# Laying the mask under local attention scores in eight column-tiled products instead of two

## What was changed

The product of 64 rows by 128 columns for each bank becomes four products of 64 rows by 32 columns, one for each window, with the same 512 moving columns each. The order is by window and then by bank. The score products, which have the form 64 rows by 32 columns already, are as before. One semaphore increment (`s_mo`), which nothing waits for, stands between the two waits and the first mask product.

```diff
-            s_vo, s_po = sem("windows_open"), sem("values_open")
+            s_vo, s_po, s_mo = sem("windows_open"), sem("values_open"), sem("masks_open")
...
                         if back:
                             pe.wait_ge(s_qte, n)
                             pe.wait_ge(s_kte, n)
-                            for a in range(2):
-                                r = slice(a * DH, a * DH + DH)
-                                pe.matmul(banks(S_BANK[a]), selb[r, :], winb[r, 0 if t else 1, :].unsqueeze(1).to_broadcast([DH, H // 2, 2 * WIN]),
-                                          start=True, stop=False)
+                            pe.sem_inc(s_mo, 1)
+                            for w in range(NW):
+                                for a in range(2):
+                                    r = slice(a * DH, a * DH + DH)
+                                    pe.matmul(banks(S_BANK[a])[WIN * w:WIN * w + WIN], selb[r, WIN * w:WIN * w + WIN],
+                                              winb[r, 0 if t else 1, :].unsqueeze(1).to_broadcast([DH, H // 2, 2 * WIN]), start=True, stop=False)
                             for i in range(H // 2):
                                 for a in range(2):
```

## What the kernel has to compute

```python
def local_attention(q, k, v):
    ...
    mask = (it < jb) | (it > jb + w) | (jb == -1)
    sim = jnp.einsum('bhwie,bhwje->bhwij', bq, bk2) * QK_SCALE
    sim = jnp.where(mask, -jnp.finfo(sim.dtype).max, sim)
    attn = jax.nn.softmax(sim, -1)
    out = jnp.einsum('bhwij,bhwje->bhwie', attn, bv2)
    return out.reshape(b, h, n, d)
...
for i in range(DEPTH):                     # DEPTH = 6
    x = attn_layer(shift_tokens(x), Wqkv[i], q_scale[i], k_scale[i], Wo[i]) + x
    x = ffn_layer(shift_tokens(x), ln_g[i], ln_b[i], W1[i], b1[i], W2[i], b2[i]) + x
```

## The kernel as it stood

| | before |
|---|---|
| time, median of 3 runs (lowest to highest) | 4335.94 us (4330.21 to 4338.74) |
| span of the profiled execution | 4346.0 us |
| TensorE matmul (PE) busy | 4065.5 us, 94% |
| TensorE weight load (PEld) busy | 2656.7 us, 61% |
| VectorE (DVE) busy | 3341.4 us, 77% |
| ScalarE (ACT) busy | 2354.6 us, 54% |
| GpSimd (POOL) busy | 2609.8 us, 60% |

### Profiler output for the unedited kernel

The page is one execution under the profiler, slowest core; times in us unless marked ns, Lnnn a source line. Parts: engine busy times, 40 slices in busy tenths (PEclk is TensorE's granted clock), DMA queues, the critical chain, the costliest instruction groups (busy, mean ns, idle before and its releaser), DMA issues. The chain is left out here.

```text
span 4346.0 us, 164404 instructions
## 1 busy us (share of the span) xinstructions
PE 4065.5 (94%) x68429; PEld 2656.7 (61%) x68429; DVE 3341.4 (77%) x5657; ACT 2354.6 (54%) x3362; POOL 2609.8 (60%) x3605
## 2 busy tenths in 40 slices
PE   4988999979998999999999999999899998999998
PEld 2554333347676677765677666777667676677765
DVE  7785988858877787877878767887778887787876
ACT  3664777745555455554555545555445555455553
POOL 5452111067775478772787737777457785478771
PEclk9998999989999999999999999999999999999999
DMA  2222111133232132321323313332123322132321
GB/s 76 84 81 66 55 52 57 35 80 85 77 80 68 43 80 76 81 70 43 79 77 82 78 31 82 77 83 77 51 60 82 80 78 70 44 81 74 82 69 40
DMA packets 218147, 300.55 MB, mean 69 GB/s; under 512 B 44337, under 2 KB 112049, under 8 KB 216625
## 3 DMA queue, kind: packets, MB, share of 16 engines
q1 hardware_dynamic: 217520, 290.63, 24.9%
HBM read 60.29 MB, written 14.68 MB: 17 GB/s over the span
## 5 line engine op out<-in xcount | busy, mean ns | idle before, releaser
L1586 ACT ACTIVATE ls_r<-PS 128x1024 f32<-128x1024 f32 x192 | 196.5, 1023 | 771.5 <-PE PS L1416 745.1
L1713 DVE TENSOR_TENSOR ls_a<-PS,TC 128x1024 f32<-128x1024 f32 x384 | 467.8, 1219 | 67.7 <-ACT ls_r L1586 62.5
L1723 DVE TENSOR_REDUCE ls_ss<-ls_r 128x16 f32<-128x1024 f32 x384 | 465.9, 1215 | 65.8 <-ACT ls_r L1624 65.8
L1293 POOL TENSOR_TENSOR ls_a<-ls_a,ls_q 128x1024 f32<-128x1024 f32 x192 | 453.4, 2362 | 92.7 <-DVE ls_q L1718 91.8
L1718 DVE TENSOR_TENSOR ls_q<-PS,TS 128x512 f32<-128x512 f32 x768 | 491.5, 682 | 0.0
L1316 POOL TENSOR_TENSOR ls_a<-ls_a,ls_q 128x1024 f32<-128x1024 f32 x192 | 456.3, 2377 | 2.6 <-DVE ls_a L1713 2.6
L1507 PE MATMUL PS<-WO,ls_r 128*128 128x128 f32 x3072 | 398.6, 284 | 1.0 <-ACT ls_r L1628 1.0
L1624 ACT ACTIVATE ls_r<-PS 128x1024 f32<-128x1024 f32 x186 | 190.7, 1025 | 384.6 <-PE PS L1481 384.6
L1313 POOL TENSOR_TENSOR ls_a<-ls_a,ls_rn 128x1024 f32<-128x1024 f32 x192 | 365.1, 1901 | 29.2 <-DVE ls_rn L1783 14.6
L1481 PE MATMUL PS<-WQ,ls_xsT 128*128 128x512 f32 x744 | 382.6, 638 | 0.0
L1507 PEld LDWEIGHTS PS<-WO,ls_r 128*128 128x128 f32 x3072 | 364.1, 194 | 17.7 <-ACT ls_r L1628 2.4
(11 more groups left out here) (281 smaller groups left out, 8479.3 us busy)
## 6 DMA issues: line engine op xcount, KB each, us to landing
ls_vb<-ls_vt SPq DMA_DIRECT2D x1152, 130.0 KB
ls_vb<-ls_vt SPq DMA_DIRECT2D x672, 65.0 KB
QT<-scratch SPq DMA_DIRECT2D x576, 32.0 KB
KT<-scratch SPq DMA_DIRECT2D x576, 32.0 KB
WQ<-wqkv SPq DMA_DIRECT2D x7, 1536.0 KB, 6.7
ls_xs<-XL SPq DMA_DIRECT2D x42, 256.0 KB, 3.1
ls_vb<-ls_vz SPq DMA_DIRECT2D x96, 65.0 KB
scratch<-QP SPq DMA_DIRECT2D x48, 128.0 KB, 1.8
```

The source lines that it names most:

```text
L1293: pool.tensor_tensor(a4[:, 1], a4[:, 1], b4[:, 1], ALU.add).then_inc(s_ck, 1)
L1713: nc.vector.tensor_tensor(v4(A[fq])[:, a], src, tab, ALU.mult).then_inc(done, 1)
L1723: nc.vector.tensor_reduce(ss[:, fq, a * H:a * H + H], v4(SQ)[:, a], AX.X, ALU.add).then_inc(done, 1)
```

## Measured

The kernel now needs 1.4% more time.

| | before | after |
|---|---|---|
| time, median | 4334.13 us (4330.21 to 4338.74, 4 runs) | 4398.38 us (4396.44 to 4400.52, 4 runs) |
| ratio to before | | 1.0137, 95% interval 1.0124 to 1.0149 |
| span of the profiled execution | 4346.0 us | 4396.5 us |

The kernel became 1.4% slower, about 60 us (the two medians alone are 64 us apart). The two profiled executions are 50.5 us apart, as that of before, at 4346.0 us, was longer than the four timed ones; what follows from the traces is about these 50.5 us.

A forecast was written before the change was run, and what follows sets the result against it. TensorE was taken to set the pace in local attention, busy 432.59 of 440.00 us. A gain of 0.107 us less 0.03 us, net 0.075 us x 192 = 14 us, gave 4322 us, range 4306 to 4340.

The forecast's parts named there:

- The change from tiles of 64x128 to 64x32 costs 0.107 us per tile and goes away: Between masks and scores: the array runs empty at the change of form; one form for both gains 0.107 us per tile.
- Eight column-tiled masks start within 0.1 us and stream side by side: At the masks: eight start within 0.1 us and overlap; the first score product follows after about 0.213 us.
- The rival in which the four column tiles share one stream and cost 102 us: At the masks: run one after another, 0.85 us instead of 0.32, giving 4438 us; slower in all had chance 0.14.
- The increment costs 0.03 us in each tile: Ahead of the masks: the weight load waits 0.18 us behind an increment elsewhere, 0.13 us here; 0.03 us taken as cost.
- TensorE work behind the masks is unchanged: Behind the masks in each tile: the projections on TensorE stay as they were, with no gain or loss.
- Nearly all of the gain is on the path: In local attention: nearly all of the 14 us shortens the run, as VectorE's and ScalarE's work follows the scores.

## Looking back

### Why the prediction was wrong: the masks gained, and the instruction stream paid more

The forecast was 4322 us, 14 us less than before, in a range of 4306 to 4340 us; measured were 4398.38 us. The main cause of the 1.4%: TensorE ran out of instructions. The change adds 12 instructions to each tile, which moves all later code against the borders of the 256-instruction blocks in which it is brought in. Eight mask products in the old form, with neither column tiles nor the increment, took 4384.51 us, 0.88% above the kernel before (4344.41 us beside it). The semaphore increment alone took 0.40% more than before, both together 1.62%, and the whole change, which has the new form besides, 1.37%. That place is what counts, and not number alone, is shown by the kernel before with its loop moved from place 45 to 85 of a block: as many executed instructions, and 3.03% slower. The stops end with the transfers: in eight traces TensorE went on 1.15 to 1.61 us after a transfer of a block of instructions ended, at each of 183 stops of more than 0.9 us.

Step by step:

- *The change from tiles of 64x128 to 64x32 costs 0.107 us per tile and goes away.* Right. The scores start 0.22 us after the masks instead of 0.32. Against eight products in the old form, also with the increment, the 27 steady turns of a layer are 3.3 us shorter, 0.12 us each. A kernel with two masks in the new form, which leaves out the masks of three windows in four, took 21 us less than one with two in the old form, 0.11 us for each of 192 tiles. The Trainium skill (TensorEngine Tiling (Array Packing), Key Properties) says that a change of tiling mode drains the engine; the 0.1 us agree.
- *Eight column-tiled masks start within 0.1 us and stream side by side.* Right: 0.41 us for all eight. The rival in which the four column tiles share one stream and cost 102 us is refuted by the same 0.41 us.
- *The increment costs 0.03 us in each tile.* Wrong in kind. With the increment alone added, the turns after the first are 14.81 us, and 14.79 without; the weight load ahead of the masks waits 0.12 us in the median with it and without. It costs 2.2 us in the first turn of each layer instead. There the engine waits for the transposed q with a block border 256 instructions behind: the wait moved from the product into the sequencer, which no longer reads ahead past it, and the next block's transfer starts 1.1 to 1.8 us after the masks instead of 0.5 to 1.1 us before them. 17 us in all by the measured times.
- *TensorE work behind the masks is unchanged.* This is the step that failed, by 38 us (twelve instructions alone) to 53 us (twelve instructions on top of the increment, 1.62% less 0.40%). The work is unchanged, but it stops at other places: 1.2 to 2.1 us in the first projection behind the loop, 1.9 to 2.6 us in the last weighted values, about 0.4 us in one of four steady turns, and, with the increment, 1.3 to 1.6 us in the last scores. The sum counted how long the instructions run and never that they have to be brought in. The profile of before did show the danger: its longest stop put down to issue, 2.5 to 2.9 us, splits the weighted values of one tile in each layer after 69 records, with no partner to blame.
- *Nearly all of the gain is on the path.* It is, and so is each stop: TensorE sets the pace. The recorded idle time put down to issue grew by 49.9 us where the span grew by 50.5 us, which is a coincidence, as the masks gain some 20 us beside it. A further loss is the clock, which the forecast had at full speed throughout: behind the first mask product the lower level of 1.2 GHz was granted for 103 us before and 133 us after. A projection at the head of a layer takes 3.78 us at it and 1.98 at 2.4 GHz. In the first turn of a layer it was never granted before, and in four layers of six after, at the wait and the stop there. With the loop at place 85, where a stop stands in each pass, it set in 13 times inside the loop and before never. That the stops bring it on is likely from this, but no run holds the clock apart from them. The forecast range ended at 4340 us, as it held gains and losses within the masks alone.

What the blocks show and what stays open: in the tail of layer 3 no block of before is used up in less than 3.4 us, and TensorE stops at none of the borders but the first; after, two blocks are used up in about 1.6 us, and TensorE stops 1.50 and 1.26 us for the next one. The stop in the last weighted values is of another kind: its block lasted 9.2 us with the stop, but the transfer of the next one started only 1.0 us after the first weighted value, when TensorE had waited for ScalarE. The first border behind the loop stops TensorE in every kernel here, 2.5 to 2.9 us in before, whatever stands there; why was not tried. The place of the costly stop with the loop at 85 was named before that kernel ran, but its length was not: 1.0 us expected, 2.2 measured. There the border lies at the start of the weighted values, which also follow an increment and a wait, and the transfer started 1.0 to 1.8 us behind their first product, as at the head of a layer with the increment. That the held sequencer explains the whole difference is likely, but it was not tried by taking that increment away. The count also missed a stop of 0.4 to 1.1 us in each pass when the changed kernel's loop was moved to 168; that move gained 10 to 17 us where 20 to 45 were expected.

### What to carry to other kernels

Where TensorE runs long stretches of tiny products (here 256 instructions in 1.4 to 1.6 us), the instruction stream is a resource with its own limit. Before adding instructions to such a kernel, look for runs of equal products split in two with "issue" as the releaser, count where the blocks of 256 fall, and set the place of the loop anew after each change of the code; a time taken without that compares places, not ideas. An operation that gathers waits ahead of a product is not free either when a border is near: here a wait in the product let the sequencer read on, and one ahead of it did not. And where a row is longer than its equals, read its granted clock before looking for another reason.

### What the runs showed of the hardware that I had not expected

- A border reached in a dense stretch stops TensorE for 1.2 to 2.6 us in the changed kernel, though the transfer of 16 KB itself takes about 1.1 us; TensorE goes on 1.15 to 1.61 us after the transfer ended. When the border is crossed with the sequencer held just ahead of it, TensorE has the next block 3.4 to 4.1 us after the first product of the stretch, 42 times of 42 in the kernel before with its loop at place 85.
- The place of a loop in a block, with the executed instructions the same, moved the time by 3.0% (4476.45 us against 4344.61 us of the kernel before beside it).
- With a stop of 2.2 us in each pass, the lower clock of 1.2 GHz set in 13 times inside a loop in which it had never been granted without these stops.
- Mask products in one column tile each overlap with the scores of other tiles: with two masks of 64x32, the first score product starts 0.01 us after the first mask.

```profile
2301.06 0.39 PE L1394 MATMUL PS<-winb,selb 64*32 64x512 bf16 x2
2301.07 1.74 PE L1401 MATMUL PS<-ls_kT,ls_qT 64*32 64x64 f32 x128
```

The first row is the masks and the second the scores, in a steady turn.
